# Embedding convolution in five packed passes, last token norms in another order, mixer weights loaded and prepared in the token stage

## The edit

- The input is laid out on the host as three blocks of columns in 128 rows, so that rows 80 to 127 hold other taps of some channels; five matmuls a tile replace seven. A row of the input has 770 columns a sample where it had 256. It is loaded by eight transfers, one per tile, ahead of the layer weights. TensorE waits for its tile's transfer; the start waits for three small transfers.
- Last norms: gain and bias go from VectorE to GpSimd, and the statistics and the application of the second norm of tile t-1 now stand between those of the first norm of tile t.
- The mixer's weights get buffers that span both stages; they are loaded between the token layers, and GpSimd folds the taps between the last layer and the last norms. `outw` and `fusw` no longer lie in the state buffers.

```diff
+def mixer_weights(m):
+    ...   # buffers and semaphores of all mixer weights, held over both stages
-def tok_stage(nc, a, R, XT, ident):
+def tok_stage(nc, a, R, XT, ident, mw, mw_done):
+    PASSES = 5
+    SHIFT = (0, 1, 2, L + 2, 2 * L + 2)
+    XW = 3 * L + 2
-        xin = m.sb("xin", [P, B, LP])
+        xin = m.sb("xin", [P, B, XW])
-        ew = m.sb("ew", [P, TAPS, P])
+        ew = m.sb("ew", [P, PASSES, P])
@@ token stage, sync
-            sp.wait_ge(s_ms, 1)
-            sp.dma_start(xin[:, :, HALO:HALO + L], a["x"].rearrange("b c t -> c b t")).then_inc(s_x, 16)
+            def load_x(t):
+                sp.dma_start(xin[:, 2 * t:2 * t + 2, :], a["x"][:, 2 * t:2 * t + 2, :]).then_inc(s_xt[t], 16)
             sp.dma_start(ew[:, :, :], a["ew"]).then_inc(s_x, 16)
+            load_x(0)
             sp.dma_start(cols[:, :], a["tok_cols"]).then_inc(s_x, 16)
             sp.dma_start(ident[:, :], a["ident"]).then_inc(s_x, 16)
+            for t in range(1, TILES):
+                load_x(t)
             sp.dma_start(dww[:, :, :], a["dww"]).then_inc(s_wl, 16)
...
+            def mixer_loads():
+                for dst, src in (...):          # the eleven weights, cw with a broadcast to 128 rows
+                    sp.dma_start(dst, src).then_inc(mw_done["weights_loaded"], 16)
+                sp.wait_ge(s_dt, 1)
+                sp.dma_start(mw["dtw"][XR - RANK:XR, :, :], a["dtw"]).then_inc(mw_done["weights_loaded"], 16)
             load(0, 0)
             load(1, 1)
             for lp in range(1, LAYERS // 2):
+                if lp == 2:
+                    mixer_loads()
@@ token stage, gpsimd, behind the last layer
+            pool.wait_ge(mw_done["weights_loaded"], 192)
+            for d in range(2):
+                x_half = mw["inw"][:, d, 0:2 * P].rearrange("p (c e) -> p c e", c=2)
+                for k in range(4):
+                    ins = nc.gpsimd.tensor_tensor(mw["cw"][:, d, :, k, :], mw["cw"][:, d, :, k, :], x_half, ALU.mult)
+            ins.then_inc(mw_done["taps_ready"], 1)
+            def gain(t):
+                r = R[:, SUB * t:SUB * (t + 1), :]
+                pool.wait_ge(s_ap, first_norm(t) + 1)
+                nc.gpsimd.tensor_tensor(r, ln[0][:, :, :], G, ALU.mult).then_inc(s_f, 1)
+                pool.wait_ge(s_f, 2 * t + 1)
+                nc.gpsimd.tensor_tensor(r, r, Bf, ALU.add).then_inc(s_f, 1)
             for t in range(TILES):
-                rstd(0, eps6, base + 2 * t)
-                rstd(1, eps5, base + 2 * t + 1)
+                rstd(0, eps6, first_norm(t), first_norm(t - 1) + 1 if t else None)
+                if t >= 1:
+                    rstd(1, eps5, second_norm(t - 1), second_norm(t - 2) + 1 if t >= 2 else None)
+                gain(t)
+            rstd(1, eps5, second_norm(TILES - 1), second_norm(TILES - 2) + 1)
@@ token stage, tensor
-                for k in range(TAPS):
+                pe.wait_ge(s_xt[t], 16)
+                for k in range(PASSES):
                     mm = nc.tensor.matmul(PC[:, :].rearrange("p (b t) -> p b t", b=2), ew[:, k, :],
-                                          xin[:, 2 * t:2 * t + 2, k:k + L], start=(k == 0), stop=(k == TAPS - 1))
+                                          xin[:, 2 * t:2 * t + 2, SHIFT[k]:SHIFT[k] + L],
+                                          start=(k == 0), stop=(k == PASSES - 1))
@@ token stage, vector
             for t in range(TILES):
                 dve.wait_ge(s_t1, base + t + 1)
-                stats(0, 0, PT[t % 2], base + 2 * t)
-                if t == 0:
-                    dve.wait_ge(s_t2, base)
+                stats(0, 0, PT[t % 2], first_norm(t))
+                if t >= 1:
+                    second_stats(t - 1)      # waits for both steps of gain(t - 1)
+                    dve.wait_ge(s_f, 2 * t)
                 else:
-                    second_apply(t - 1)
-                apply(0, PT[t % 2], base + 2 * t)
-                dve.wait_ge(s_ap, base + 2 * t + 1)
-                r = R[:, SUB * t:SUB * (t + 1), :]
-                nc.vector.tensor_tensor(r, ln[0][:, :, :], G, ALU.mult).then_inc(s_f, 1)
-                dve.wait_ge(s_f, 2 * t + 1)
-                nc.vector.tensor_tensor(r, r, Bf, ALU.add).then_inc(s_f, 1)
-                dve.wait_ge(s_f, 2 * t + 2)
-                stats(0, 1, r, base + 2 * t + 1)
+                    dve.wait_ge(s_t2, base)
+                apply(0, PT[t % 2], first_norm(t))
+                if t >= 1:
+                    second_apply(t - 1)
+            second_stats(TILES - 1)
             second_apply(TILES - 1)
@@ mixer stage: its loads and its folding of the taps are gone
-            for dst, src in (...):
-                sp.dma_start(dst, src).then_inc(s["weights_loaded"], 16)
-            pool.wait_ge(s["weights_loaded"], WL)
-                    ins = nc.gpsimd.tensor_tensor(cw[:, d, :, k, :], cw[:, d, :, k, :], x_half, ALU.mult)
-        outw, fusw = hs[0][:, :, 0:CH * P], hs[1][:, :, 0:P]
```

More of the change, by code:

```diff
@@ L50, in apart @@
     eng.nop(nofuse=True)
-def tok_stage(nc, a, R, XT, ident):
+def mixer_weights(m):
+    S, CH, K, RANK = 16, 2, 4, 8
+    XR = 2 * S + RANK
+    w = {"inw": m.sb("inw", [P, 2, 4 * P]), "mcol": m.sb("mcol", [P, 2, CH, 3]), "alog": m.sb("alog", [P, 2, CH, S]),
+         "xpw": m.sb("xpw", [P, 2, CH, XR]), "outw": m.sb("outw", [P, 2, CH * P]), "fusw": m.sb("fusw", [P, 2, P]),
+         "fusb": m.sb("fusb", [P, 1]), "gb": m.sb("mix_gb", [P, 2, P]), "eye3": m.sb("eye3", [6 * S, 2 * S]),
+         "dg": m.sb("m_dg", [P, 2, CH, P]), "cw": m.sb("m_cw", [P, 2, CH, K, P]), "dtw": m.sb("dtw", [XR, 2, CH * P])}
+    done = {n: m.sem("m_" + n) for n in ("weights_loaded", "taps_ready")}
+    return w, done
+def tok_stage(nc, a, R, XT, ident, mw, mw_done):
     TAPS, HALO, LAYERS = 7, 3, 8
@@ L60, in tok_stage @@
     LP = L + 2 * HALO
+    PASSES = 5
+    XR, RANK = 40, 8
+    SHIFT = (0, 1, 2, L + 2, 2 * L + 2)
+    XW = 3 * L + 2
     VT = TAPS - 3
@@ L95, in tok_stage @@
         PC = m.ps("PC", [P, TOK])
-        s_x = m.sem("x_loaded")
+        s_x = m.sem("embed_weights_loaded")
+        s_xt = [m.sem(f"x_loaded{t}") for t in range(TILES)]
         s_wl = m.sem("weights_loaded")
@@ L123, in tok_stage, with first_norm, second_norm @@
         s_f = m.sem("final_chain")
-        s_bn2 = m.sem("bn_stats2_done")
+        s_dt = m.sem("dt_weights_zeroed")
         block = ctx.enter_context(nc.Block())
+        NORMS = (LAYERS + 1) * TILES
+        def first_norm(t):
+            return NORMS + max(2 * t - 1, 0)
+        def second_norm(t):
+            return NORMS + (2 * t + 2 if t + 1 < TILES else 2 * TILES - 1)
         @block.sync
         def _(sp):
-            sp.wait_ge(s_ms, 1)
-            sp.dma_start(xin[:, :, HALO:HALO + L], a["x"].rearrange("b c t -> c b t")).then_inc(s_x, 16)
+            def load_x(t):
+                sp.dma_start(xin[:, 2 * t:2 * t + 2, :], a["x"][:, 2 * t:2 * t + 2, :]).then_inc(s_xt[t], 16)
             sp.dma_start(ew[:, :, :], a["ew"]).then_inc(s_x, 16)
+            load_x(0)
             sp.dma_start(cols[:, :], a["tok_cols"]).then_inc(s_x, 16)
             sp.dma_start(ident[:, :], a["ident"]).then_inc(s_x, 16)
+            for t in range(1, TILES):
+                load_x(t)
             sp.dma_start(dww[:, :, :], a["dww"]).then_inc(s_wl, 16)
@@ L144, in load @@
                              ).then_inc(s_lw[i], 16)
+            def mixer_loads():
+                for dst, src in ((mw["inw"][:, :, :], a["inw"]), (mw["cw"][:, :, :, :, :], a["m_cw"].partition_broadcast(P)),
+                                 (mw["mcol"][:, :, :, :], a["mcol"]), (mw["alog"][:, :, :, :], a["alog"]),
+                                 (mw["xpw"][:, :, :, :], a["xpw"]), (mw["outw"][:, :, :], a["outw"]),
+                                 (mw["fusw"][:, :, :], a["fusw"]), (mw["fusb"][:, :], a["fusb"]),
+                                 (mw["gb"][:, :, :], a["mix_gb"].partition_broadcast(P)),
+                                 (mw["eye3"][:, :], a["eye3"]), (mw["dg"][:, :, :, :], a["m_dg"])):
+                    sp.dma_start(dst, src).then_inc(mw_done["weights_loaded"], 16)
+                sp.wait_ge(s_dt, 1)
+                sp.dma_start(mw["dtw"][XR - RANK:XR, :, :], a["dtw"]).then_inc(mw_done["weights_loaded"], 16)
             load(0, 0)
@@ L155, in _ @@
         def _(pool):
-            nc.gpsimd.memset(xin[:, :, 0:HALO], 0.0)
-            nc.gpsimd.memset(xin[:, :, HALO + L:], 0.0).then_inc(s_ms, 1)
+            nc.gpsimd.memset(mw["dtw"][:, :, :], 0.0).then_inc(s_dt, 1)
             nc.gpsimd.memset(mhalf[:, :], -0.5)
@@ L162, in _, with rstd @@
             nc.gpsimd.memset(HP[:, :, HALO + L:], 0.0).then_inc(s_ms, 1)
-            pool.wait_ge(s_ms, 2)
-            def rstd(i, eps, k):
+            pool.wait_ge(s_ms, 1)
+            def rstd(i, eps, k, used=None):
                 pool.wait_ge(s_mv, k + 1)
-                if not isinstance(k, int) or k >= 2:
-                    pool.wait_ge(s_ap, k - 1)
```

(105 more changed lines are left out.)

## The program it belongs to

```python
# token stage
h = conv1d(x, embed_w, padding=3) + embed_b           # 80 -> 128 channels, 7 taps
h = ln(h) * norm0_g + norm0_b
for p in layers: h = block(h, p)                      # 8 layers: depthwise conv of 7 taps, norm, MLP of 384
h = ln(h, eps=1e-6) * final_g + final_b               # the last token norm
# mixer (two directions), on the normed h
h = h + mixer(layernorm(h))                           # layernorm with eps=1e-5
# in the mixer, for each direction
xi = silu(causal_conv1d(x @ in_w_x, conv_w, 4 taps) + conv_b)
# then x_proj, dt_proj, softplus, a scan over 256 steps with 16 states, gate, out_w, fusion_w
# then: expert choice layer, attention, and a layer with 64 experts
```

## The kernel as it stood

| what | value |
|---|---|
| median of 3 runs | 3384.96 us (3384.36 to 3395.14) |
| the profiled execution, its own time | 3386.54 us |
| its span | 3384.7 us |
| mean granted TensorE clock | 0.952 |
| busy share PE / DVE / ACT / POOL | 87% / 73% / 54% / 57% |
| embedding, first statistics of tile 0 to those of tile 7 | 22.33 to 75.69 us |
| last norms, gain of tile 0 to gain of tile 7 | 595.24 to 644.19 us |
| end of the last copy of the last norms | 651.42 us |
| first instruction of the mixer stage | 652.29 us |
| first convolution of the mixer | 669.89 us |

### Its profile

One profiled execution on the slowest core, in us unless ns is written; L12 is line 12 of the kernel. 1 busy time (PEld: TensorE's weight loads), 2 busy tenths in 40 slices (PEclk: granted clock), 3 DMA queues, 4 the chain that ended last, 5 costly groups with the idle time before them and its releaser, 6 DMA issues. The chain is left out here.

```text
span 3384.7 us, 39608 instructions
## 1 busy us (share of the span) xinstructions
PE 2937.5 (87%) x11767; PEld 1807.5 (53%) x11767; DVE 2469.7 (73%) x4229; ACT 1828.9 (54%) x3255; POOL 1939.7 (57%) x1529
## 2 busy tenths in 40 slices
PE   7788888289899898998698999699999779999999
PEld 3344443133344343333376777477777556777676
DVE  2888887579999999999567766456556456666665
ACT  1455554166556565665176777455555445555554
POOL 1888886356777777677574555132323235555555
PEclk9899999599999999999898999899999989999999
DMA  1000000022112121221103210343433164444543
GB/s 43 5 5 5 10 5 1 30 75 76 63 75 76 63 76 63 75 76 64 75 1 81 71 32 20 117 150 113 138 122 129 61 158 105 105 113 113 114 109 90
DMA packets 105716, 245.46 MB, mean 73 GB/s; under 512 B 7706, under 2 KB 46235, under 8 KB 92835
## 3 DMA queue, kind: packets, MB, share of 16 engines
q1 hardware_dynamic: 105506, 242.93, 24.5%
HBM read 205.55 MB, written 37.36 MB: 72 GB/s over the span
## 5 line engine op out<-in xcount | busy, mean ns | idle before, releaser
L753 POOL TENSOR_TENSOR hc<-hs,Cs 128x1024 f32<-128x1024 f32 x256 | 603.3, 2361 | 274.6 <-DVE hs L1123 266.6
L1123 DVE TENSOR_TENSOR_SCAN hs<-dA,dbx 128x1024 f32<-128x1024 f32 x256 | 584.6, 2284 | 21.0 <-ACT dA L1047 2.0
L2356 POOL TENSOR_TENSOR x_hl<-x_hf,x_hh 128x512 fp32r<-128x512 f32 x272 | 352.2, 1297 | 315.5 <-ACT x_hh L2488 314.0
L1047 ACT ACTIVATE dA<-dl,negA 128x510 f32<-128x510 f32 x512 | 339.0, 712 | 320.7 <-DVE hs L1123 320.2
L868 PE MATMUL PY<-hc,ident 128*128 128x512 f32 x1024 | 494.0, 605 | 12.4 <-POOL hc L753 10.5
L1117 DVE TENSOR_TENSOR dbx<-du,dbx 128x1024 f32<-128x1024 f32 x256 | 309.1, 1208 | 45.9 <-PE dbx L860 45.2
L2481 ACT ACTIVATE x_s<-xP 128x512 f32<-128x512 f32 x272 | 161.8, 598 | 256.9 <-PE xP L2406 255.9
L1832 POOL TENSOR_TENSOR th2s<-th,ri 128x256 f32<-128x256 f32 x128 | 79.2, 618 | 385.1 <-DVE ri L2133 384.8
L868 PEld LDWEIGHTS PY<-hc,ident 128*128 128x128 f32 x1024 | 195.5, 192 | 182.3 <-issue 131.9
L1340 POOL TENSOR_TENSOR hl<-hb,hh 128x512 fp32r<-128x512 f32 x128 | 183.8, 1453 | 170.1 <-ACT hh L1518 169.2
L2601 DVE TENSOR_TENSOR xP<-xP,x_share 128x512 f32<-128x512 f32 x256 | 177.5, 693 | 129.0 <-PE xP L2412 75.8
(11 more groups left out here) (300 smaller groups left out, 7373.7 us busy)
## 6 DMA issues: line engine op xcount, KB each, us to landing
Cs<-state_outputs SPq DMA_DIRECT2D x64, 1024.0 KB, 4.7
x_share<-expert_shares SPq DMA_DIRECT2D x128, 512.0 KB, 6.5
head_dots<-dots SPq DMA_DIRECT2D x32, 1024.0 KB, 4.5
by_head<-head_dots SPq DMA_DIRECT2D x32, 1024.0 KB, 4.8
wb<-token_weights SPq DMA_DIRECT2D x8, 2048.0 KB, 13.8
x_raw<-in_x_w SPq DMA_DIRECT2D x24, 272.0 KB, 3.1
wb<-in_e_w SPq DMA_DIRECT2D x2, 2048.0 KB, 10.4
w<-in_tok_w SPq DMA_DIRECT2D x16, 192.0 KB, 2.5
```

The lines of the kernel that those rows point to most:

```text
L753: nc.gpsimd.tensor_tensor(hc[n % NHC][:, :, :], hs[n % NHS][:, :, :], Cs[k % 2][:, n % CG:n % CG + 1, :].to_broadcast([P, CH, TOK]), ALU.m ...
L1047: ins = nc.scalar.activation(dst[:, :, lo:lo + L - 1], src[:, :, lo:lo + L - 1], ACT.Exp, scale=negA[:, d, c, n:n + 1])
L1123: nc.vector.tensor_tensor_scan(order(d, hs[n % NHS][:, :, :]), order(d, dA[d][n % NDA][:, :, :]), order(d, dbx[n % 2][:, :, :]), 0.0, ALU. ...
L2356: nc.gpsimd.tensor_tensor(hl[k][:, :], hf[g % 3][:, :], hh[k][:, :], ALU.subtract).then_inc(s["hidden_split"], 1)
```

## Forecast, written ahead of the run

TensorE was taken to bound the embedding, and a loop through GpSimd's gain the last norms. Embedding minus 16, last norms minus 5 and mixer's start minus 12 sum to 33 us, giving 3352 us, range 3342 to 3363.

## On the chip

The edit saved 0.59% of the run time.

| what | before | after |
|---|---|---|
| median of 5 runs | 3385.93 us (3384.36 to 3395.14) | 3370.45 us (3364.94 to 3371.17) |
| span of the profiled execution | 3384.7 us | 3366.0 us |
| granted TensorE clock, mean | 0.952 | 0.950 |
| embedding, first statistics of tile 0 to those of tile 7 | 53.36 us | 36.19 us |
| last norms, first statistics to end of the last copy | 60.45 us | 75.31 us |

The ratio is 0.9941 (95% interval 0.9926 to 0.9957): 0.6% faster, half of what was forecast, and outside the stated range of 3342 to 3363 us. The table says where: two of the three parts gave what they should, the middle one, the last norms, became 15 us longer.

What follows compares the result with a forecast made beforehand.

Steps and rivals of the forecast that it cites:

- embedding minus 16: Embedding, bounded by TensorE: five passes instead of seven, period 7.62 to about 5.85 us, last statistics at 59.5 instead of 75.7.
- last norms minus 5: Last norms: period 6.99 to about 5.9 us; seven periods give 7.5, less 1.4 for the last tile and slower GpSimd.
- mixer's start minus 12: Mixer start: ScalarE's 9.39 us weight wait and the convolution's wait for taps go, GpSimd folding while idle; minus 12 us.
- forecast loop: Last norms, one tile: gain on GpSimd 2.8, second statistics 1.4, first application 1.6, back to gain; about 5.9 us.
- slower GpSimd steps: Last norms: GpSimd steps slow beside VectorE, taking back some more of the 7.5 us that seven periods give.
- small weights that land at 24 to 26 us: Embedding: VectorE's first instruction waits for weights queued behind all input, about 6.85 MB; first statistics stood at 22.3 us.
- Both waits that were named: Mixer start: ScalarE's 9.39 us for weights, and the first convolution's for taps until 2.8 us after ScalarE; both go.

## Afterwards

### Why the prediction was wrong

It forecast 3352 us by three terms: embedding minus 16, last norms minus 5, mixer's start minus 12. Measured were 3370.45 us and a ratio of 0.9941 (0.9926 to 0.9957). The faster side was right; the size was not, and one term is the cause: the last norms took 14.9 us more instead of 5 less. Beside GpSimd's gain steps VectorE's second application took 3.13 us instead of 1.11, and behind it VectorE sat idle 2.06 us for a turn (transposition) that TensorE issued too late for the new order.

- **The last norms are the step that failed.** The prediction said that taking gain and bias off VectorE would shorten the loop of a tile from 7.0 to 5.9 us. The stretch went from 60.45 us to 75.31 us: plus 15 instead of minus 5. With this part alone put back as it was, the stretch was 60.45 us again and the kernel took 3359.44 us, 29.2 us below the kernel before. The loss arises in the last norms and not in the stages behind.
- **First error in that step: the other order on VectorE meets an unchanged order on TensorE.** The forecast loop held three terms, gain on GpSimd 2.8 us, second statistics 1.4 and first application 1.6. The second application and the first statistics stood in none of them: they were to be over while GpSimd was at the gain, and free of waits. But TensorE turns tile t+2 for the first statistics only behind the turn of tile t's second norm, and the second application which that waits for is now the last thing that VectorE does in a period. VectorE therefore sat idle 2.06 us in each of six periods, 12.4 us together. With that turn issued ahead and nothing else changed, the idle time was gone, the period fell from 9.4 to 7.21 us, the stretch from 75.31 to 62.42 us, and the kernel took 3354.96 us. That is 2.2 of the 3.5 us by which the period missed the forecast.
- **Second error: the price of running beside GpSimd.** The prediction allowed for slower GpSimd steps. They kept 1.26 to 1.30 us, and it is VectorE that was slowed. Its second application, from SBUF to SBUF, went from 1.11 to 3.13 us for four instructions. With a wait that let it start only behind the gain it took 1.11 us again, but the wait of 2.72 us cost more, and the kernel took 3375.28 us. With the PSUM statistics put in its place beside the first gain step (and the earlier turn), it took 2.05 us, the period 5.83 us, the stretch 53.62 us and the kernel 3348.25 us. That this period is near the forecast 5.9 us is luck: VectorE was busy through all of it, 2.05 us of it with the slowed application, and nothing waited for GpSimd's gain, which was to bound the forecast loop. With the turn issued ahead and the application still at 3.13 us the period was 7.21. The rest of the miss, 1.3 us, is put down to the slow application: at 1.11 us VectorE would need about 5.2 us a period (an estimate, 7.21 less 2.02), less than the forecast loop. No run had the overlap without the slowing.
- **A sign of the second error stood in the trace of before.** In the token layers VectorE's residual addition, two SBUF inputs, took 1.33 us where it began beside a GpSimd step on 128x512, and 0.68 us a tile later with none beside it:

```profile
566.00 1.27 POOL L189 TENSOR_TENSOR prod<-prod 128x512 f32<-128x512 f32 x1
...
566.49 1.33 DVE L490 TENSOR_TENSOR HP<-HP,yo 128x512 f32<-128x512 f32 x1
...
573.38 0.68 DVE L490 TENSOR_TENSOR HP<-HP,yo 128x512 f32<-128x512 f32 x1
```

- **But the second application itself showed nothing there.** In the old order it ran beside GpSimd's reciprocal root on 128x4, recorded with 1.03 us, and took 1.11 us. So it is the gain steps on 128x512 that hold it up, and not every GpSimd instruction does. The first application, the same operation read from PSUM, took 0.39 to 0.41 us an instruction all through the token layers, also beside the GpSimd step of 566.00 above:

```profile
599.55 1.11 DVE L457 TENSOR_SCALAR ln<-R,mv,rs 128x128 f32<-128x128 f32 x4 [0.18 <-POOL rs L171]
599.73 1.03 POOL L171 TENSOR_TENSOR rs<-ve,mhalf 128x4 f32<-128x4 f32 x1
```

- The Trainium skill, SBUF — State Buffer, "Who interferes with whom", says that VectorE and GpSimd share a pair of SBUF ports, that an instruction takes it for its whole length and the other engine "**fully blocks**", and that a `tensor_scalar` in a two-port mode and, against a GpSimd instruction that reads SBUF, a VectorE instruction with two SBUF inputs are open to that. The trace agrees for the gain steps: in the changed kernel, of the four instructions of the second application that began at 591.14 us, two took 0.34 us as ever, one 1.29 and one 1.41, and each of the long ones ended 0.08 to 0.09 us after one of the two gain steps (592.59 and 593.93). It does not agree for the root, recorded with 1.03 us, beside which the application kept its 1.11. In which mode the application ran, the trace does not show.
- **The embedding was right in its mechanism, and its size a little low.** The forecast was 16 us from a period of 5.85 us and small weights that land at 24 to 26 us behind the tripled input. The period was 5.73 us, and the weights had landed by 20.8 us, as the DMA moved 381 GB/s while busy and not 320. From tile 2 on VectorE waited for TensorE again, as forecast. (At 24 to 26 us TensorE was still in the passes of tile 2, 22.46 to 26.92, which the forecast had as done; nothing hung on it.) The last statistics came 18.6 us earlier: TensorE started 4.7 us earlier (6.57 us instead of 11.29), and the way from there to the last statistics was 13.9 us shorter (50.5 us instead of 64.4).
- **The mixer's start was right:** 12 us forecast, and from the end of the last norms to the first convolution 18.47 us became 6.06, minus 12.4. Both waits that were named are gone. GpSimd folded the taps in 5.96 us ahead of the last norms, where it then waited 9.8 us more.
- The sum from the trace is minus 18.6 (embedding), minus 0.4 (layers between), plus 14.9 (last norms), minus 12.4 (mixer's start): 16.5 us, and the convolution starts 16.6 us earlier. At the end of the kernel the medians differ by 15.5 us.

What stays open: with the earlier turn the stretch was 2 us longer than with the last norms put back, yet the kernel was 4.5 us faster by the medians. From the mixer's first convolution to the end, all in unchanged code, the profiled executions of the six kernels took 2712.7 to 2719.3 us, with no order that follows the edits; the kernel with the last norms put back had the longest. No experiment took these stages apart.

### What to carry to other kernels

When one engine's order of work is changed, write down one period of every engine that feeds it: a turn or copy that was early in the old order can become the last link in the new. When work moves to GpSimd, price what VectorE will do beside it, from rows where the two already overlap: here an application from SBUF to SBUF paid 2 us for the two gain steps beside it, statistics read from PSUM paid nothing. If the overlap can't be avoided, try the instruction that reads PSUM there: with the turn already issued earlier, that brought the kernel from 3354.96 to 3348.25 us. And when a number of a forecast comes true, look whether the chain behind it is the one that was forecast.

### What the runs showed of the hardware

- In the last norms GpSimd was not slowed and VectorE was: the four instructions of an application, 0.34 us each, took 3.13 us beside two gain steps, 2.05 beside one, 1.11 beside none. Elsewhere GpSimd's steps were longer too: in the token layers of the kernel before, a sum on 128x512 that began while VectorE's addition of two SBUF inputs ran (567.41) took 1.53 us, and 1.26 with VectorE idle (83.77). Which of the two pays was not isolated.
- An input of 6.3 MB in rows of 6,160 bytes (eight transfers) came with 381 GB/s while the DMA was busy, one of 2.1 MB in rows of 1,024 bytes with 320. The two windows hold other transfers too, so the row length as the cause was not isolated.
- Tripling the bytes of the input cost the start nothing: VectorE's first statistics moved from 22.33 to 20.87 us, because TensorE could begin with the first of eight transfers (6.57 us instead of 11.29). When the small weights landed, at 20.8 us, it had turned tile 0 and was nearly through the passes of tile 1, which ended at 21.2.
